# More dummy matmuls around TensorE's first steps and near its end, and a new order of the groups' steps

## What was changed

Four dummy matmuls are added to the ten of the warm-up. Behind them come three pairs more, and three pairs between `set_gram_b` and `gram(0)`; they write a bank of group 3, which is free then. Six pairs stand near the end of TensorE's list and wait for `y3` of group 0 or 1, so that the bank they write is free: one pair before and one behind `down3(1, ...)`, four behind the last real matmul. The product of `ones` and `b1_sq` goes to bank 6 and not to bank 7. All engines' lists have a new order; the cut shows the parts at the start, around the middle and at the end.

```diff
-WARM_UP = 10
+WARM_UP, KEEP = 14, 2
...
-                pe.matmul(banks[:, 7, 0, 0:H0], ones[:], b1_sq[:], start=True, stop=True).then_inc(set_pe, 1)
+                pe.matmul(banks[:, 6, 0, 1:1 + H0], ones[:], b1_sq[:], start=True, stop=True).then_inc(set_pe, 1)
...
+            def busy(psum, count):
+                for i in range(count):
+                    pe.matmul(psum[:, 0, :], ones[:], ones[:], start=True, stop=True)
+
+            def keep_clock(k, turn):
+                busy(bank_b(k), KEEP)
+
+            def keep_clock_late(k, turn):
+                until(pe, "y3", k)
+                busy(bank_a(k), KEEP)
...
# TensorE, start
-            set_gram(0); set_gram_b(0); neighbours(0); gram(0); neighbours(1); neighbours(2); square_sums(0)
-            hidden(0, 0); gram(1); set_prop(0); spread_rms(0); neighbours(3); hidden(0, 1); square_sums(1); gram(2)
+            keep_clock(3, 0); keep_clock(3, 1); keep_clock(3, 2); neighbours(0); set_gram(0); set_gram_b(0)
+            keep_clock(3, 3); keep_clock(3, 4); keep_clock(3, 5); gram(0); neighbours(1); neighbours(2)
+            square_sums(0); neighbours(3); gram(1); hidden(0, 0); spread_rms(0); set_prop(0); square_sums(1)
...
# TensorE, around x1_t(2) and x1_t(3)
-            even_taps(0, 0); even_taps(0, 1); both_taps(0, 0); messages(1); x1_t(2); both_taps(0, 1); codes(2)
-            x1_t(3); gather(0); odd_taps(1, 0); gather(1); gate_x(0, Z_GATE); conv1(2); distances(2); odd_taps(1, 1)
+            down(3, 3); messages(1); gather(0); gate_x(0, Z_GATE); odd_taps(1, 0); gate_nmp(0, Z_GATE)
+            gate_conv(0, Z_GATE); x1_t(2); gather(1); x1_t(3); odd_taps(1, 1); hidden_n(0); codes(2); codes(3)
...
# TensorE, end
-            down3(0, 1); gather3(2); down3(1, 0); down3(1, 1); hidden3(2, 0); hidden3(2, 1); gather3(3); down3(2, 0)
-            down3(2, 1); hidden3(3, 0); hidden3(3, 1); down3(3, 0); down3(3, 1)
+            hidden3(1, 0); hidden3(1, 1); gather3(2); keep_clock_late(0, 0); down3(1, 0); down3(1, 1)
+            keep_clock_late(0, 1); hidden3(2, 0); hidden3(2, 1); down3(2, 0); gather3(3); down3(2, 1); hidden3(3, 0)
+            hidden3(3, 1); down3(3, 0); down3(3, 1); keep_clock_late(1, 0); keep_clock_late(1, 1)
+            keep_clock_late(0, 2); keep_clock_late(1, 2)
...
# ScalarE, start
-            set_gram(0); high(0); full(0); set_w1(0); high(1); full(1); high(2); full(2); spread_rms(0); high(3)
+            high(0); full(0); set_gram(0); set_w1(0); high(1); full(1); high(2); full(2); high(3); full(3)
...
# VectorE, start
-            set_gram(0); low(0); set_gram_b(0); product(0); low(1); mean_square(0); set_prop(0); low(2)
+            low(0); set_gram(0); set_gram_b(0); product(0); low(1); mean_square(0); set_prop(0); product(1); low(2)
```

More of the change, by code:

```diff
@@ L518, in _ @@
                 pe.matmul(banks[:, 1, 0, :], ones[:], ones[:], start=True, stop=True)
-            set_gram(0); set_gram_b(0); neighbours(0); gram(0); neighbours(1); neighbours(2); square_sums(0)
-            hidden(0, 0); gram(1); set_prop(0); spread_rms(0); neighbours(3); hidden(0, 1); square_sums(1); gram(2)
-            hidden(0, 3); hidden(0, 2); gram(3); square_sums(2); hidden(1, 0); down(0, 0); down(0, 1); down(0, 2)
-            down(0, 3); hidden(2, 0); spread_rms(1); square_sums(3); hidden(1, 1); hidden(3, 0); spread_rms(2)
@@ new lines, in _ @@
+            hidden(0, 1); hidden(1, 0); gram(2); hidden(0, 3); hidden(0, 2); gram(3); square_sums(2); down(0, 0)
+            down(0, 1); down(0, 2); down(0, 3); hidden(2, 0); spread_rms(1); square_sums(3); hidden(1, 1)
+            hidden(3, 0); hidden(1, 2); hidden(1, 3); spread_rms(2); down(1, 0); down(1, 1); hidden(2, 1)
+            spread_rms(3); x1_t(0); down(1, 2); down(1, 3); hidden(3, 1); hidden(2, 3); hidden(2, 2); codes(0)
+            hidden(3, 2); conv1(0); down(2, 0); down(2, 1); down(2, 2); messages(0); down(2, 3); odd_taps(0, 0)
@@ new lines, in _ @@
+            odd_taps(0, 1); x1_t(1); down(3, 0); hidden(3, 3); codes(1); distances(0); even_taps(0, 0)
+            even_taps(0, 1); both_taps(0, 0); both_taps(0, 1); distances(1); conv1(1); down(3, 1); down(3, 2)
+            down(3, 3); messages(1); gather(0); gate_x(0, Z_GATE); odd_taps(1, 0); gate_nmp(0, Z_GATE)
+            gate_conv(0, Z_GATE); x1_t(2); gather(1); x1_t(3); odd_taps(1, 1); hidden_n(0); codes(2); codes(3)
+            even_taps(1, 0); even_taps(1, 1); both_taps(1, 0); conv1(2); distances(2); gate_x(0, R_GATE)
@@ new lines, in _ @@
+            gate_nmp(0, R_GATE); gate_conv(0, R_GATE); messages(2); both_taps(1, 1); gate_nmp(0, N_GATE); conv1(3)
+            gate_conv(0, N_GATE); gate_x(1, Z_GATE); gate_nmp(1, Z_GATE); gate_conv(1, Z_GATE); hidden_n(1)
+            odd_taps(2, 0); gather(2); gate_x(1, R_GATE); gate_nmp(1, R_GATE); gate_conv(1, R_GATE); y1_t(0)
+            prop_in(0); hidden_n(2); gate_nmp(1, N_GATE); gate_conv(1, N_GATE); distances(3); messages(3)
+            gate_x(2, R_GATE); gate_nmp(2, R_GATE); odd_taps(2, 1); hop(0, 1); y1_t(1); prop_in(1); even_taps(2, 0)
@@ new lines, in _ @@
+            even_taps(2, 1); hop(1, 1); hop(0, 2); both_taps(2, 0); both_taps(2, 1); hop(0, 3); odd_taps(3, 0)
+            gather(3); hop(1, 2); gate_x(2, Z_GATE); gate_nmp(2, Z_GATE); gate_conv(2, R_GATE); odd_taps(3, 1)
+            gate_conv(2, Z_GATE); gate_nmp(2, N_GATE); gate_conv(2, N_GATE); hop(1, 3); hidden_n(3); even_taps(3, 0)
+            even_taps(3, 1); both_taps(3, 0); both_taps(3, 1); y1_t(2); gate_x(3, R_GATE); gate_nmp(3, R_GATE)
+            gate_x(3, Z_GATE); gate_nmp(3, Z_GATE); gate_conv(3, R_GATE); gate_conv(3, Z_GATE); gate_nmp(3, N_GATE)
@@ new lines, in _ @@
+            gate_conv(3, N_GATE); prop_in(2); hop(2, 1); gather3(0); y1_t(3); hop(2, 2); prop_in(3); hop(2, 3)
+            hop(3, 1); hidden3(0, 0); hidden3(0, 1); gather3(1); hop(3, 2); down3(0, 0); down3(0, 1); hop(3, 3)
+            hidden3(1, 0); hidden3(1, 1); gather3(2); keep_clock_late(0, 0); down3(1, 0); down3(1, 1)
+            keep_clock_late(0, 1); hidden3(2, 0); hidden3(2, 1); down3(2, 0); gather3(3); down3(2, 1); hidden3(3, 0)
+            hidden3(3, 1); down3(3, 0); down3(3, 1); keep_clock_late(1, 0); keep_clock_late(1, 1)
@@ L734, in set_gates @@
                 copy(w31_hi[:], w31f).then_inc(set_act, 1)
-            set_gram(0); high(0); full(0); set_w1(0); high(1); full(1); high(2); full(2); spread_rms(0); high(3)
-            full(3); silu(0, 1); silu(0, 0); silu(0, 3); silu(0, 2); set_rows(0); set_conv1(0); set_conv2(0)
-            spread_rms(1); silu(1, 0); silu(1, 1); spread_rms(2); silu(1, 2); x1_high(0); silu(1, 3); x1_full(0)
-            spread_rms(3); set_both(0); conv1_relu(0); conv1_high(0); pairs_high(0); silu(2, 1); silu(2, 0)
@@ new lines, in _ @@
+            spread_rms(0); silu(0, 1); silu(0, 0); silu(0, 3); silu(0, 2); set_rows(0); set_conv1(0); spread_rms(1)
+            set_conv2(0); silu(1, 0); silu(1, 1); silu(1, 2); silu(1, 3); spread_rms(2); spread_rms(3); x1_high(0)
+            x1_full(0); silu(2, 1); silu(2, 0); set_both(0); set_gates(0); silu(2, 2); conv1_relu(0); conv1_high(0)
+            silu(2, 3); pairs_high(0); message(0); factors(0, 0); factors(0, 1); silu(3, 0); points_high(0)
+            x1_high(1); x1_full(1); odd_sum(0); silu(3, 2); silu(3, 1); factors(1, 1); factors(1, 0); points_high(1)
@@ new lines, in _ @@
+            edges(0); edges(1); silu(3, 3); conv1_high(1); conv1_relu(1); message(1); conv_high(0); nmp_high(0)
+            pairs_high(1); nmp_high(1); x1_high(2); x1_high(3); x1_full(2); x1_full(3); odd_sum(1); gate_z(0)
+            hidden_n(0); factors(2, 1); factors(2, 0); points_high(2); factors(3, 1); conv1_high(2); conv1_relu(2)
+            pairs_high(2); gate_r(0); message(2); edges(2); factors(3, 0); conv_high(1); gate_z(1); three_z(0)
+            points_high(3); gate_n(0); hidden_n(1); nmp_high(2); gate_r(1); conv1_high(3); conv1_relu(3); three_z(1)
@@ new lines, in _ @@
+            hidden_n(2); gate_n(1); odd_sum(2); pairs_high(3); message(3); edges(3); apply1(0); multiple(0, 2)
+            multiple(0, 1); multiple(1, 2); apply1(1); multiple(1, 1); multiple(0, 0); conv_high(2); nmp_high(3)
+            multiple(1, 0); gate_r(2); gate_z(2); odd_sum(3); three_z(2); hidden_n(3); gate_n(2); conv_high(3)
+            apply2(0); apply2(1); gate_r(3); gate_z(3); three_z(3); apply1(2); gate_n(3); multiple(2, 2)
+            multiple(2, 1); multiple(2, 0); agg3(0); multiple(3, 2); apply1(3); multiple(3, 1); hidden3(0, 0)
@@ L757, in _ @@
+            hidden3(0, 1); agg3(1); multiple(3, 0); apply2(2); hidden3(1, 0); hidden3(1, 1); agg3(2); hidden3(2, 0)
+            apply2(3); hidden3(2, 1); agg3(3); hidden3(3, 0); hidden3(3, 1); apply3(0); apply3(1); apply3(2)
+            apply3(3)
         @block.vector
@@ L1079, in set_gram_b @@
                 step(V.tensor_scalar(gram_c[:], banks[:, 6, 0, 0:1], 2.0 / (H0 * P), None, ALU.mult))
```

(66 more changed lines are left out.)

## What the kernel has to compute

```python
x = layernorm(x + L0(x, adj))   # (eps*x + adj@x) @ W1 + b1 (512 wide), rmsnorm, silu, @ W2 + b2
x = layernorm(x + L1(x, adj))   # 1x1 conv, bn, relu, 17-tap conv, bn, relu(h + x);
                                # A = exp(-squared distance of 3-wide codes) * adj;  A @ relu(x @ Wm + bm);
                                # GRU gates r, z, n of both results and of x
x = layernorm(x + L2(x, adj))   # three hops: curr = (adj / row_sum) @ curr, weighted sum, leaky relu
x = layernorm(x + L3(x, adj))   # ((1 + eps)*x + adj@x) @ W1 + b1 (256 wide), relu, @ W2 + b2
```

## The kernel as it stood

| | us |
|---|---|
| time, median of 3 runs | 189.31 (188.99 to 189.37) |
| the profiled execution: its own time | 188.9 |
| its span on the slowest core (core 3); the others 181.9 to 187.0 | 187.1 |
| TensorE busy, of the span | 167.3 (89%) |
| VectorE busy | 138.2 (74%) |
| ScalarE busy | 92.9 (50%) |
| GpSimd busy | 71.6 (38%) |

### One profiled run, no edit

One profiled execution on the slowest core, in us unless ns is written; L12 is line 12 of the kernel. 1 busy time (PEld: TensorE's weight loads), 2 busy tenths in 40 slices (PEclk: granted clock), 3 DMA queues, 4 the chain that ended last, 5 costly groups with the idle time before them and its releaser, 6 DMA issues.

```text
span 187.1 us, 3277 instructions; the slowest of 8 cores (181.9 to 187.1 us)
## 1 busy us (share of the span) xinstructions
PE 167.3 (89%) x1155; PEld 151.6 (81%) x1155; DVE 138.2 (74%) x405; ACT 92.9 (50%) x169; POOL 71.6 (38%) x74
## 2 busy tenths in 40 slices
PE   7587999999999996999999999999999968877940
PEld 7586988979899995999989899999897858676830
DVE  1114589799999997886075299585986799998992
ACT  2012496275888535235434671954523674743353
POOL 1360397350120346006040222806096226557442
PEclk9999999999999999699999999999999999999997
DMA  6899700000000040000000000000000000000023
GB/s 143 250 309 317 241 4 0 2 4 0 0 0 5 0 112 5 0 0 0 4 2 0 0 4 0 0 0 4 2 0 0 4 0 2 0 5 0 0 112 112
DMA packets 4480, 7.67 MB, mean 41 GB/s; under 512 B 624, under 2 KB 1648, under 8 KB 4464
## 3 DMA queue, kind: packets, MB, share of 16 engines
q1 hardware_dynamic: 4032, 6.85, 12.0%
q10 hardware_dynamic: 432, 0.61, 1.2%
HBM read 6.41 MB, written 1.05 MB: 40 GB/s over the span
## 4 chain that ended last, share of the span: by engine, by line
PE 61%; DVE 20%; issue 7%; ACT 4%; DMA 3%; POOL 3%; ACTq 0%; SPq 0%; DVEq 0%; POOLq 0%
PE banks L208 12%; PE banks L214 12%; PE banks L209 11%; PE banks L210 11%; PE banks L317 4%; DMA work<-in_w1t 3%; DVE work L955 3%; DVE work L834 3%; DVE stats L793 3%; PE banks L490 2%; POOL rstd L1148 2%; DVE work L782 2%; PE banks L293 1%; DVE mv L799 1%; PE banks L499 1%
## 5 line engine op out<-in xcount | busy, mean ns | idle before, releaser
L214 PE MATMUL banks<-work 128*128 128x128 f32 x192 | 28.6, 304 | 5.2 <-ACT work L683 2.7
L214 PEld LDWEIGHTS banks<-work 128*128 128x128 f32 x192 | 26.4, 215 | 7.6 <-ACT work L683 3.3
L1148 POOL TENSOR_TENSOR rstd<-ve,minus_half 128x4 f32<-128x4 f32 x16 | 16.7, 1043 | 38.3 <-DVE ve L803 38.1
L219 ACT ACTIVATE halves<-banks 128x512 fp32r<-128x512 f32 x16 | 9.5, 595 | 18.2 <-PE banks L214 14.6
L317 PE MATMUL banks<-w,work 128*128 128x128 f32 x128 | 15.7, 277 | 0.0
L317 PEld LDWEIGHTS banks<-w,work 128*128 128x128 f32 x128 | 15.1, 192 | 0.4 <-issue 0.2
L955 DVE SCALAR_TENSOR_TENSOR work<-banks,row_inv,work 128x128 f32<-128x128 f32 x48 | 13.2, 343 | 2.5 <-PE banks L214 2.2
L208 PE MATMUL banks<-halves,wt_hi 128*128 128x512 f32 x36 | 14.7, 407 | 0.1
L209 PE MATMUL banks<-halves,wt_hi 128*128 128x512 f32 x36 | 14.1, 392 | 0.0
L210 PE MATMUL banks<-halves,wt_lo 128*128 128x512 f32 x36 | 14.1, 392 | 0.0
L569 ACT ACTIVATE work<-work,cols_ident 128x512 f32<-128x512 f32 x16 | 10.8, 719 | 5.2 <-DVE work L782 5.1
(11 more groups left out here) (189 smaller groups left out, 482.3 us busy)
## 6 DMA issues: line engine op xcount, KB each, us to landing
work<-in_at SPq DMA_DIRECT2D x4, 256.0 KB, 7.9
ad<-in_ad SPq DMA_DIRECT2D x4, 256.0 KB, 6.6
out<-work SPq DMA_DIRECT2D x4, 256.0 KB, 2.1
work<-in_x SPq DMA_DIRECT2D x3, 256.0 KB, 9.3
factor_points<-in_even_taps SPq DMA_DIRECT2D x1, 576.0 KB, 9.0
work<-in_odd_taps SPq DMA_DIRECT2D x1, 512.0 KB, 10.6
work<-in_products_ih SPq DMA_DIRECT2D x1, 384.0 KB, 9.4
work<-in_x ACTq DMA_DIRECT2D x1, 256.0 KB, 6.5
```

The costliest lines, as they stand in the source:

```text
L214: last = pe.matmul(psum[:, g, :], lhs(g), rhs(g), start=(g == 0), stop=(g == G - 1), skip_group_check=True)
L219: return nc.scalar.activation(to, from_, ACT.Copy)
L1148: return Q.tensor_tensor(to, base, minus_half[:], ALU.pow)
```

## A guess before measuring

The prediction took TensorE to bound the kernel, running slowly at the start. Its terms, 3 + 1 - 0.5 = 3.5 us, of which 3.1 were kept, gave 186.2 us, with a range of 183.2 to 189.2.

## Measured

Run time went down by 4.8%.

The changed kernel takes 0.952 of the time before, with an interval of 0.947 to 0.957: 179.6 and 180.7 us against 189.3 us (median of 4). The median over all its executions is higher, 182.19 us (179.63 to 184.84), since in two of the four a single core took 181.9 or 183.0 us where the others took about 177.5; ratios are taken from fast runs alone, so these two are not in it, and neither are an execution of 198.1 us of the new order without dummies and one of 200.8 us of the changed kernel repeated, in which the four cores of one half of the chip ran at a lower clock. The forecast was 186.2 us, at the least 183.2: the way is right, but the gain of 9.1 us is nearly three times the 3.1 us that were forecast.

The account below looks back on a forecast made before the run.

Parts of the forecast that it names:

- The start: Up to the two `neighbours` behind `gram(0)`: dummies raise the clock and `neighbours(0)` goes before `set_gram`, together about 3 us earlier.
- The middle: At `x1_t(3)`: of 2.09 us waiting and 1.7 us lost to the low clock, the new list saves 1 us.
- The end: Near the end of TensorE's list: two pairs of dummies on the path cost at most 1 us, counted as 0.5.
- The reserve of 0.4 us for the loads: Early groups: loads until 23 us may hold them back, so 3.1 us of the 3.5 us sum was kept.
- The way to a slower time: Before `gram(0)`: clock doesn't rise, 24 added instructions delay it to about 18 us; about 191.0 us, slower has chance 0.15.

## Afterwards

### Why the prediction had the way right and the size wrong

The main cause of the gain of 9.1 us (ratio 0.952) is TensorE's clock together with the waits that let it fall. The dummies at the start bring 3.8 us, shown by the old order with those dummies alone (184.9 against 188.7 us). Dummies in one wait for VectorE in the middle brought a further 2.1 us (182.8 us), of which 1.5 are the clock behind that wait. The rest, 3.0 us down to 179.8, is by the traces useful work in that wait and in later ones; it was not taken apart by a run. By itself the new order took 183.8 us, 0.972 of the time before. The forecast was a gain of 3.1 us: 3 for the start, 1 for the middle, 0.5 lost at the end, 0.4 held back for the loads.

- **The start: mechanism right, size near.** The prediction said that more dummies bring 2.4 GHz by 9 us, that `gram(0)` starts at about 13.5 instead of 15.4, that two `neighbours` steps behind it save 1.5 us, and that all of it gives about 3 us (the two terms add up to 3.4). Measured: 2.4 GHz by 6 to 7 us over the eight cores, `gram(0)` at 13.2, and `square_sums(0)` behind them 4.5 us earlier on the slowest core (15.75 for 20.23). The sum left out that `gram(0)` itself also nearly doubles its rate, 0.77 us for 1.42 until the next step starts. With the dummies alone in the old order 3.8 us arrived in the time.
- **The middle: the step that failed.** The prediction found both costs, 2.09 us of waiting for VectorE ahead of the fourth transpose of x1 and 1.7 us at a clock of 0.57 behind it, and counted only 1 us of these 3.8, "since VectorE's own chain must still catch up and other waits may open". VectorE's chain set the wait, but it set nothing behind it. The new order put gates and convolution taps there; the stretch from 65 to 80 us has 14.82 us of TensorE at a clock of 1.00, and neither cost shows. With the wait left in place and dummies in it, the time fell by 2.1 us, twice what was counted for wait and clock together. Time at half clock on a full engine comes back in full: in the kernel before, four cores kept their clock behind this wait and took 1.5 us less from there to the end than the four that lost it. In the old order with dummies at the start and in this wait TensorE was then busy for all of the 50 us from 80 to 130, and VectorE for 32.9, so TensorE set the pace there.
- **Not in the sum at all: the last third.** The prediction gave the new order nothing behind 80 us. Before, TensorE waited 1.11 and 1.61 us for ScalarE ahead of two aggregations of the fourth layer, and 1.28 us for VectorE ahead of the first hop of the third group. The changed kernel has neither of the first two, and 0.78 us in place of the third; it pays with a new wait of 1.00 us at 90.85 us. From 80 us to its last real matmul TensorE is idle for 5.4 us in the old order with start and middle filled (94.00 less 88.57 busy), and for 4.3 us in the new order without late dummies (90.99 less 86.72). With the 2.05 us of the middle wait these 1.1 us account for the 3.0 above.
- **The end: 0.5 us too dear.** The late dummies were to cost 0.5 us and keep no clock that counts. They cost nothing and bring nothing: with `set_bn`, a step of four tiny operations on VectorE, moved ahead in both kernels, the time is 179.59 us without them and 179.67 with them. The two pairs between real matmuls run where TensorE would wait for other engines.
- **The reserve of 0.4 us for the loads** did not show as a cost: the wait for x is 0.95 us, and its work starts at 8.31 us.
- **The way to a slower time did not come about.** It was that the clock stays at half ahead of `gram(0)` and the added dummies stand on the path. The twelve dummies ahead of `gram(0)` took 1.58 us, 0.13 each, with 0.39 us of waiting left behind them. (The change adds 32 instructions ahead of `gram(0)`; the 24 of the prediction leave out the eight of the warm-up.)
- **Not foreseen: single cores that lose 3 to 4 us.** In some executions a core of the changed kernel takes 181 to 183 us. In the one that was traced, VectorE's `set_bn` comes after GpSimd's sum of x and b2 has begun, two operations of 0.15 us take 1.10 and 1.21 us, TensorE idles for 1.6 us, and its clock then falls: the mean from 24 to 40 us is 0.89, and 32 instructions take 5.29 us instead of the 3.81 of a good core. With `set_bn` moved ahead and nothing else in the lists, no core of 32 did so and the time was 179.8 us with a spread of 0.2. Whether the loss comes hangs on which of the two starts first; GpSimd's sum waits for the last loads, and began at 22.71 us on the core with the loss and at 24.45 on a good core of the same execution. A core of 181 us came in all four executions of the changed kernel without its late dummies, and in three of eight with them; why so often in the former is open.

### What to carry to other kernels

Count a wait of the bounding engine twice where the clock falls behind it: the wait, and half of the stretch at half clock that follows. Ahead of a wait that can't be filled with work, dummies return the second part (1.5 us behind the wait for 16 instructions here), and where the engine is full behind it, take that gain whole. And when a time spreads between executions while nearly all cores agree, compare a slow and a good core of one execution, instruction by instruction: what differs first points at the cause, and a kernel with that one thing moved can show it.

### What the runs showed of the hardware that was not expected

- The same idle time did not always have the same effect. In one execution of the kernel before, TensorE idled 2.09 to 2.16 us ahead of the fourth transpose of x1 on all eight cores. On four of them the granted clock fell behind it (the next aggregation took 1.91 us on core 3), on the other four it held (1.06 us on core 1). With dummies at the start alone it fell on all eight, after 2.05 to 2.12 us.
- Idle times of 1.2 and 0.4 us, with 1 us of small matmuls between them, were followed by a fall as well (to 0.89 as the mean from 24 to 40 us). But in the new order without dummies one core ran at 2.4 GHz at 7.56 us, right behind 2.00 us of idle, and fell only after that.
- The records of the granted clock can be wrong at the start. For the kernel before, core 3 shows 1.00 from 0 to 20 us, while its matmuls run at 0.23 us each; core 0 of the same execution, with the same durations, shows 0.57 from 15 to 20 us. The durations decide.
- A VectorE operation on 128x2 elements was held for 1.1 to 1.2 us by GpSimd's operation on 128x512 when both inputs lay in SBUF. In the changed kernel the same shows at 11.97 us, where `gram_lo` (128x128) takes 1.06 us instead of 0.29. An operation with one input in PSUM was not held: with `set_bn` ahead, one on 128x512 that began at 22.96 us, 0.03 us behind GpSimd's sum, took its usual 0.75 us.
